# A decoder's second self attention on TensorE: a causal mask in four 64x64 matmuls, and a new order of the issue list

## The chip, the cores and the metric

The kernel runs on one core of one Trainium2 chip. The metric is the device time of one execution in microseconds; lower is better. A core has five engines that run their own instruction lists in order and meet at semaphores: TensorE (matmuls and transposes), VectorE, ScalarE, GpSimd and SyncE (which issues loads and stores).

## The reference

Two decoder layers over 64 sequences of 128 tokens of width 128, post-norm. Each layer is self attention, cross attention and a feed-forward part, each added to its input and normalised. The change touches only the second layer's self attention:

```python
qkv = x @ w_qkv                                   # 64 x 128 x 384
q, k, v = heads(q), heads(k), heads(v)            # 16 heads of 8
q, k = rope(q), rope(k)
scores = einsum('bhqd,bhkd->bhqk', q, k) * 8**-0.5
scores = where(tril, scores, finfo.min)           # causal mask
out = einsum('bhqk,bhkd->bhqd', softmax(scores), v)
x = layernorm(x + out.reshape(B, S, D) @ w_out)
```

## The kernel before

The stages run one after the other: windowed self attention of layer 0, cross attention of layer 0, its experts, then the second self attention (`attend_narrow`), then cross attention and the feed-forward part of layer 1. Constants and small copies for `attend_narrow`, the causal mask among them, are made at the end of the experts' stage.

`attend_narrow` works on one sequence at a time, in two units of eight heads. Every engine has a function `step(u)` that is run for each of the 128 units (and some steps ahead and behind), and each engine's list is written out by hand; no planner orders it. In step u TensorE works on several units and sequences at once. With i the sequence of unit u and j = 0 or 1 its half:

- t = u - 2 is the unit whose exponentials are turned (`turn_half(t, 0)` and `turn_half(t, 1)`, L1121: four transposes each, into banks W[0] and W[1]) and multiplied with the values (L1174, eight matmuls of 32 columns of the array, into W[3]).
- b = i + 1 is the sequence whose queries and keys are projected (L1132, in the step with j = 0; four weights, two of them the weights turned by a quarter for the rotation) and whose values are projected (L1145, with j = 1).
- a = i + 2 is the sequence whose x is turned (L1148, with j = 1), and o = i - 2 the one whose output is projected (L1143, with j = 1).
- u itself gets its mask (L1154: two matmuls of a 128x128 identity in bf16 with a 128 x 512 mask, one for each bank of the scores) and on top of it its scores (L1162: eight matmuls of 32 rows of the array). The masked scores of eight heads lie in two banks; there are two such pairs of banks, taken in turn.
- `turn_sums(u - 3)` (L1114) turns the inverse sums of a sequence, once in two steps (in those with j = 0).

fp32 matmuls appear as two passes in the profile, so four projections are x8 and eight values x16.

The order on TensorE in a step: `turn_half(t, 0)`; projections of b (j = 0) or output, values and transpose (j = 1); `turn_half(t, 1)`; mask; `turn_sums`; scores; values.

VectorE's order in a step with j = 0: copy of the first turned half (L1216); the rotation's two products of the projections (`spun`, L1226); a copy of the turned inverse sums (`invT`, L1233) and their product with the finished values (`oT`, L1236), which reads the bank W[3] that the next values overwrite; statistics of a coming sequence (L1262); the maximum of the scores of u (L1269). With j = 1: the copy, the reciprocal of the sums (L1221), sum and statistics of the output (L1243, L1245), copies of values and turned x (L1248, L1254), then the maximum (L1269). Two waits tie the lists:

```python
need(pe, oT_sb, (k - 1).done())    # TensorE, ahead of the values of sequence k
need(dve, proj_ps, b.done())       # VectorE, ahead of the products of the projections
```

ScalarE makes the eight exponentials of unit u - 1 with their sums (L1198), and after four of them copies the second turned half of unit u - 2 (L1194). GpSimd adds the rotation's products (L1286), spreads the queries under four masks (`Qm`, L1289, wanted by the scores) and does the layer norms. SyncE loads and stores.

Of the kernel before, what the change touches and what calls it, by code (L numbers as in the profile page):

```python
# [17 lines left out]
BF16 = mybir.dt.bfloat16  # L18
# [5 lines left out]
P = 128  # L24
# [50 lines left out]
def need(eng, sem, value):  # L75

    if not isinstance(value, int) or value > 0:
        eng.wait_ge(sem, value)
# [63 lines left out]
def allocate(K):  # L142

    K.SS = K.ctx.enter_context(K.nc.psum_tensor("psS", [P, 2048], F32))
    K.S = [K.SS[:, 0:1024], K.SS[:, 1024:2048]]
    K.T = K.ctx.enter_context(K.nc.psum_tensor("psT", [P, 1024], F32))
    K.W = [K.T[:, 0:512], K.T[:, 512:1024]] + [K.ctx.enter_context(K.nc.psum_tensor(f"psW{i}", [P, 512], F32))[:] for i in (2, 3)]
    K.pr = [K.sb(f"pr{i}", [P, 1024]) for i in range(4)]
    K.ident = K.sb("ident", [P, P])
    K.identb = K.sb("identb", [P, P], BF16)  # L150
    K.alibi = K.sb("alibi", [P, WH * 48])
    K.causal = K.sb("causal", [P, 4 * P], BF16)
    K.quadmask = K.sb("quadmask", [P, 4])
    K.rope = K.sb("rope", [P, 4 * P])
    K.unround = K.sb("unround", [P, 1])
    K.emptied = K.ctx.enter_context(K.nc.semaphore("emptied"))
    K.zeros = K.sb("zeros", [P, 2, P])

    K.blank = K.sb("blank", [P, BLANKS, ROW])
    K.half = K.sb("half", [P, 2])  # L160
    K.eps = K.sb("eps", [P, 1])
    K.Mself = K.sb("Mself", [P, WH * P])
    K.Nself = K.sb("Nself", [P, WH * P])
    K.Gram = K.sb("Gram", [P, 2 * P])
    K.wide = K.sb("wide", [P, 3, 4 * P])
    K.wideo = K.sb("wideo", [P, 4, P])
    K.xw = K.sb("xw", [P, 4, P])
    K.xb = K.sb("xb", [P, 2])
    K.rowb = K.sb("rowb", [P, 3, P])
    K.rw = K.sb("rw", [P, 6, P])  # L170
    K.gate = K.sb("gate", [P, EXPERTS])
    K.e1 = K.sb("e1", [P, EXPERTS + 1, HID])
    K.e2 = K.sb("e2", [P, EXPERTS + 1, HID])
    K.e3 = K.sb("e3", [P, EXPERTS + 1, 2, P])
    K.tg = K.sb("tg", [P, INNER], BF16)
    K.tu = K.sb("tu", [P, INNER], BF16)
    K.td = K.sb("td", [P, 4, P], BF16)
    K.tmean = K.sb("tmean", [P, 3])
    K.tstep = K.sb("tstep", [P, 3])
# [825 lines left out]
def attend_narrow(K, D, tag, x_dram, out_dram, nseq):  # L1005
# [4 lines left out]
    units, G, J = 2, 4, 4  # L1010
# [15 lines left out]
    with ExitStack() as ctx:  # L1026
# [3 lines left out]
        def sem(name):  # L1030
# [12 lines left out]
        qk = [sb(f"qk{i}", [P, 2 * P]) for i in range(ring)]  # L1043
        spun = [sb(f"spun{i}", [P, 2, 2 * P]) for i in range(2)]
        Qm = [sb(f"Qm{i}", [P, J * P]) for i in range(2)]
# [23 lines left out]
        shared_ps, proj_ps, S_ps, pT_ps, O_ps, inv_ps = (sem(n) for n in (  # L1069
            "shared_ps", "proj_ps", "S_ps", "pT_ps", "O_ps", "inv_ps"))  # L1070
# [5 lines left out]
        cleared, masked, eased, lnroot = sem("cleared"), sem("masked"), sem("eased"), sem("lnroot")  # L1076
# [6 lines left out]
        with nc.Block() as block:  # L1083
# [21 lines left out]
            @block.tensor  # L1105
            def _(pe):
                keep_awake(pe, W[3][:], K.ident[:], K.wide[:, 0, :], 8)
                pe.wait_ge(cleared, ring)

                def turn_sums(r):  # L1110
                    if r.live and r.slot % units == units - 1:
                        k = item(r)
                        need(pe, spread, k.done())
                        pe.transpose(W[3][:, P:2 * P], invx[k.slot % 2][:], K.ident[:]).then_inc(inv_ps, 1)  # L1114

                def turn_half(t, half):
                    if t.live:
                        need(pe, exped, t.done(2, half + 1))
                        need(pe, pT_sb[half], (t - 1).done())
                        for n in range(4):  # L1120
                            last = pe.transpose(W[half][:, n * P:(n + 1) * P],  # L1121
                                                pr[t.slot % 4][:, (4 * half + n) * P:(4 * half + n + 1) * P], K.ident[:])
                        last.then_inc(pT_ps, 1)

                def step(u):
                    t, j, i = u - 2, u.slot % units, item(u)
                    b, a = i + 1, i + 2
                    turn_half(t, 0)
                    if j == 0 and b.live:
                        need(pe, shared_sb, b.done())  # L1130
                        for n, w in enumerate((wq, wk, K.rw[:, 3, :], K.rw[:, 4, :])):
                            last = pe.matmul(W[2][:, n * P:(n + 1) * P], w, xT[b.slot][:], start=True, stop=True)  # L1132
                        last.then_inc(proj_ps, 1)
                    if j == units - 1 and bank(a):
                        o = i + (-behind)
                        last = None
                        if b.live:
                            need(pe, halves, b.done(2))
                        else:
                            need(pe, shared_sb, (a - 1).done())  # L1140
                        if o.live:
                            need(pe, oT_sb, o.done())
                            last = pe.matmul(W[2][:, 0:P], oT[o.slot % 2][:], wout, start=True, stop=True)  # L1143
                        if b.live:
                            last = pe.matmul(W[2][:, P:2 * P], xT[b.slot][:], wv, start=True, stop=True)  # L1145
                        if a.live:
                            need(pe, pnormed, a.done())
                            last = pe.transpose(W[2][:, 2 * P:3 * P], x[a.slot][:], K.ident[:])  # L1148
                        last.then_inc(shared_ps, 1)
                    turn_half(t, 1)  # L1150
                    if u.live:
                        need(pe, exped, (u - 2).done(2))
                        for half in range(2):
                            pe.matmul(K.S[u.slot % 2][:, 512 * half:512 * half + 512], K.identb[:], K.causal[:],  # L1154
                                      start=True, stop=False)
                    turn_sums(u - 3)
                    if u.live:
                        need(pe, masked, i.done())
                        for m in range(J):
                            for half in range(2):  # L1160
                                g = 2 * j + half
                                last = pe.matmul(K.S[u.slot % 2][:, 512 * half + m * P:512 * half + (m + 1) * P],  # L1162
                                                 Qm[i.slot % 2][rows(g), m * P:(m + 1) * P], qk[i.slot][rows(g), P:2 * P],
                                                 start=False, stop=(m == J - 1))
                                if m == J - 1:
                                    last.then_inc(S_ps, 1)
                    if t.live:
                        k, tj = item(t), t.slot % units
                        need(pe, pT_sb[0], t.done())
                        need(pe, pT_sb[1], t.done())  # L1170
                        need(pe, oT_sb, (k - 1).done())
                        for n, (g, m) in enumerate(heads(tj)):
                            h = J * g + m
                            last = pe.matmul(W[3][rows(m), 0:P], Vx[k.slot][:, 32 * h:32 * h + 32],  # L1174
                                             pT[t.slot % 2][:, n * P:(n + 1) * P], start=(g == 0), stop=(g == G - 1))
                            if n >= 4:
                                last.then_inc(O_ps, 1)
                pipeline(pe, step, uring, ucount, *span)
                keep_awake(pe, K.S[0][:, 0:512], K.ident[:], K.wide[:, 0, :], 5)

# [591 lines left out]
def experts_sparse(K, D, tag, routed, nseq):  # L1772
# [16 lines left out]
    with ExitStack() as ctx:  # L1789
# [44 lines left out]
        ob = [sb(f"ob{i}", [P, P]) for i in range(ring)]  # L1834

        tern, ternq = ([K.pr[t][:, half * INNER:(half + 1) * INNER] for t in range(3)] for half in range(2))
        causal, ones = K.pr[3][:, 0:P], K.pr[3][:, P:2 * P]
        tabs, tsc = sb("tabs", [P, 3]), sb("tsc", [P, 3])
        late_in, totals, mean_ps, ternary = sem("late_in"), sem("totals"), sem("mean_ps"), sem("ternary")
        consts_in = sem("consts_in")  # L1840
# [24 lines left out]
        with nc.Block() as block:  # L1865
# [149 lines left out]
            def _(dve):  # L2015
# [123 lines left out]
                for t in range(2):  # L2139
# [1 line left out]
                    r = K.rw[:, 3 + t, :].rearrange("p (h a d) -> p h a d", h=NH, a=2)  # L2141
                    dve.tensor_scalar(r[:, :, 0, :], w[:, :, 1, :], -1.0, None, ALU.mult)
                    dve.tensor_copy(r[:, :, 1, :], w[:, :, 0, :])
                for h in range(4):
                    dve.tensor_copy(K.causal[:, h * P:(h + 1) * P], causal)
                dve.wait_ge(mean_ps, 1)
                dve.tensor_scalar(K.tmean[:], W[0][:, 0:3], 1.0 / (INNER * P), 1e-5, ALU.mult, ALU.max).then_inc(ternary, 1)
                dve.wait_ge(ternary, 1)
# [42 lines left out]
def constants(nseq):  # L2191

    f = np.float32
# [18 lines left out]
        "c_token": (3 * (P * np.arange(nseq)[None, :] + q)).astype(np.uint32),  # L2212
        "c_spare": np.stack([3 * P * nseq + P * np.arange(BLANKS)[None, :] + q, 0 * q + np.zeros((1, BLANKS))], 2).reshape(
            P, -1).astype(np.uint32),
        "c_causal": np.where(rel > 0, f(-255 * 2.0 ** 120), f(0)).astype(f),
        "c_quadmask": (np.arange(P)[:, None] % 32 // HD == np.arange(4)[None, :]).astype(f),
        "c_rope": np.ascontiguousarray(np.concatenate([spin[0] * gain, spin[0], spin[1] * gain, spin[1]], 1)),
    }
# [47 lines left out]
```

## Time and profile before

| | |
|---|---|
| median of 3 runs | 2693.22 us (2688.72 to 2694.6) |
| the profiled execution | 2684.88 us |
| its span, first to last instruction | 2683.1 us |
| mean granted TensorE clock | 0.982 |
| TensorE matmuls busy | 2533.4 us (94%) |
| VectorE, ScalarE, GpSimd busy | 1849.0 us (69%), 1735.0 us (65%), 1396.8 us (52%) |
| scores of the second self attention | first start 1586.8 us, last 2085.1 us |

Times are microseconds from the start of the span. A line of the timeline merges like instructions that follow one another: start, time from the first start to the last end, engine, source line, operation, output <- input, shapes, and how many. Ends of matmuls are modelled and overlap what follows, so the distance from one start to the next is the useful figure.

### The profile page before, as it was taken

To read this page: it belongs to the slowest core of one execution; us is meant where nothing else is said; L and a number is where in the kernel's file an instruction comes from. 1 tells how busy PE (TensorE), PEld (TensorE's weight loads), DVE (VectorE), ACT (ScalarE), POOL (GpSimd) and SP (SyncE) were. 2 spreads that over 40 slices of the span, in tenths; PEclk is the share of its full clock that TensorE was granted. 3 is DMA by queue.
4 is the path that set the end of the run, shared out by engine and by line. 5 is a ranking of instruction groups with operands and counts; after the bars stand their busy time and mean duration, and the time that the engine had idled before them with its cause. 6 is when DMAs were issued, how large, how long until landed. Compare 5 with 4: busy or idle time off the path is not lost. (4 is left out here: it accounts for less than half of the span.)

```text
span 2683.1 us, 96176 instructions
## 1 busy us (share of the span) xinstructions
PE 2533.4 (94%) x30044; PEld 2012.6 (75%) x30045; DVE 1849.0 (69%) x5434; ACT 1735.0 (65%) x6375; POOL 1396.8 (52%) x2914
## 2 busy tenths in 40 slices
PE   7999999999999999798789999999999899999995
PEld 6888888577777777487667768888888688888883
DVE  4555655588888888574334448888888488888886
ACT  4666666355555555313556638888888688888883
POOL 2333333233444433166774447777777266666664
PEclk9999999899999999899999989999999999999998
DMA  5332322211111111123332211111111111111110
GB/s 155 102 89 81 88 81 67 65 49 47 49 48 48 49 48 44 38 84 87 78 79 68 65 49 50 50 51 49 53 48 41 33 31 31 31 31 31 31 28 11
DMA packets 270161, 151.37 MB, mean 56 GB/s; under 512 B 51776, under 2 KB 263744, under 8 KB 270016
## 3 DMA queue, kind: packets, MB, share of 16 engines
q1 hardware_dynamic: 261312, 131.57, 18.2%
q0 software_dynamic: 8704, 17.97, 1.9%
q8 instruction: 78, 1.28, 0.2%
q14 instruction: 67, 0.55, 0.1%
HBM read 92.52 MB, written 48.51 MB: 53 GB/s over the span
## 5 line engine op out<-in xcount | busy, mean ns | idle before, releaser
L1198 ACT ACTIVATE pr<-psS,small 128x128 f32<-128x128 f32 x1024 | 365.8, 382 | 95.9 <-DVE small L1269 93.8
L1637 DVE TENSOR_REDUCE small<-psS 128x2 f32<-128x496 f32 x512 | 321.3, 669 | 89.0 <-PE psS L1501 87.7
L1589 ACT ACTIVATE pr<-psT 120x512 f32<-120x512 f32 (+1 forms) x384 | 215.0, 595 | 136.6 <-PE psT L1497 124.1
L1485 PE MATMUL psT<-cross_Qm,cross_xf 32*120 32x512 f32 (+1 forms) x768 | 291.6, 640 | 0.5 <-ACT pr L1589 0.2
L1198 ACT ACTIVATION_READ_ACCUMULATOR pr<-psS,small 128x1 f32 x1024 | 225.7, 220 | 0.0
L1490 PE MATMUL psS<-cross_xf,cross_Qm 32*128 32x248 f32 x1024 | 207.3, 426 | 1.1 <-DVE small L1637 0.8
L1269 DVE TENSOR_REDUCE small<-psS 128x8 f32<-128x1024 f32 x128 | 156.7, 1224 | 60.4 <-PE psS L1162 60.2
L2126 DVE SCALAR_TENSOR_TENSOR experts_bgh<-experts_bth,psS 128x256 f32<-128x256 f32 x144 | 60.6, 421 | 198.8 <-ACT experts_bth L1998 198.8
L2186 POOL DMA_INDIRECT results<-experts_ob,experts_xb x144 | 138.5, 962 | 112.7 <-ACT experts_ob L2006 97.1
L965 POOL TENSOR_SCALAR pr<-pr,small 128x120 f32<-128x120 f32 x512 | 179.1, 366 | 21.0 <-DVE small L919 21.0
L823 ACT ACTIVATE pr<-psS,small 128x120 f32<-128x120 f32 x512 | 178.7, 390 | 5.0 <-DVE small L938 5.0
L1501 PE MATMUL psS<-cross_xf,cross_Qm 32*128 32x248 f32 x1024 | 180.4, 374 | 0.0
L491 ACT ACTIVATE pr<-pr,small 128x48 f32<-128x48 f32 x512 | 166.8, 331 | 2.9 <-DVE small L558 2.9
L1121 PE MATMUL psT<-ident,pr 128*128 128x128 f32 x1024 | 161.8, 281 | 0.2
L1162 PEld LDWEIGHTS psS<-self_qk,self_Qm 32*128 32x128 f32 x2048 | 125.7, 188 | 45.9 <-issue 45.9
L2177 POOL DMA_INDIRECT slots<-routed_x,experts_idx x128 | 123.2, 963 | 66.4 <-issue 38.1
L477 ACT COPY self_Y<-psW 128x512 f32<-128x512 f32 x128 | 68.7, 589 | 127.2 <-PE psW L462 127.2
L1162 PE MATMUL psS<-self_qk,self_Qm 32*128 32x128 f32 x2048 | 150.3, 285 | 0.0
L1485 PE MATMUL psS<-cross_Qm,cross_xf 32*120 32x512 f32 (+1 forms) x256 | 143.9, 642 | 0.0
L1516 PEld LDWEIGHTS psW<-pr,cross_Vx 120*32 120x32 f32 (+1 forms) x4096 | 104.0, 109 | 52.8 <-issue 51.9
L590 POOL TENSOR_TENSOR small<-small,eps 128x1 f32<-128x1 f32 x64 | 12.1, 190 | 249.4 <-DVE small L524 249.4
L1589 ACT ACTIVATE pr<-psS 120x512 f32<-120x512 f32 (+1 forms) x128 | 76.1, 595 | 99.0 <-PE psT L1497 99.0
(331 smaller groups left out, 8084.6 us busy)
## 6 DMA issues: line engine op xcount, KB each, us to landing
self_parts<-results SPq DMA_DIRECT2D x64, 192.0 KB, 2.4
slots<-blank SPq DMA_DIRECT2D x18, 520.0 KB, 4.5
experts_xb<-slots SPq DMA_DIRECT2D x144, 65.0 KB, 2.0
self_near<-in_x SPq DMA_DIRECT2D x128, 64.0 KB, 1.9
between<-self_xo SPq DMA_DIRECT2D x128, 64.0 KB, 1.6
cross_x<-between SPq DMA_DIRECT2D x128, 64.0 KB, 1.8
cross_res<-between SPq DMA_DIRECT2D x128, 64.0 KB, 1.8
self_x<-in_x SPq DMA_DIRECT2D x64, 64.0 KB, 1.8
```

Of the source, the lines that this page charges most:

```text
L491: last = act.activation(head(pr[e.slot], h), head(pr[e.slot], h), ACT.Exp, bias=nmax[e.slot % 2][:, h:h + 1], accum_out=tot[e.slot][:, h:h ...
L823: last = act.activation(pr[b.slot][:, i * P:i * P + CTX], S0[:, i * P:i * P + CTX], ACT.Exp, bias=nmax[b.slot % 2][:, i:i + 1], accum_out= ...
L965: last = pool.tensor_scalar(pr[w.slot][:, i * P:i * P + CTX], pr[w.slot][:, i * P:i * P + CTX], inv[w.slot][:, i:i + 1], 1.0, ALU.mult, AL ...
L1121: last = pe.transpose(W[half][:, n * P:(n + 1) * P], pr[t.slot % 4][:, (4 * half + n) * P:(4 * half + n + 1) * P], K.ident[:])
L1162: last = pe.matmul(K.S[u.slot % 2][:, 512 * half + m * P:512 * half + (m + 1) * P], Qm[i.slot % 2][rows(g), m * P:(m + 1) * P], qk[i.slot] ...
L1198: last = act.activation(pr[e.slot % 4][:, cols], K.S[e.slot % 2][:, cols], ACT.Exp, bias=nmax[e.slot % 4][:, n:n + 1], accum_out=tot[k.slo ...
L1269: dve.tensor_reduce(nmax[u.slot % 4][:], src, AX.X, ALU.max, negate=True).then_inc(maxed, 1)
L1485: pe.matmul(to[0:size, :], xf[t.slot][rows(g), every][:, places[ck]], Qm[t.slot][rows(g), :], start=True, stop=False)
L1490: pe.matmul(to[:, 0:CTX + P], Qm[c.slot][rows(g), P * j0:P * j0 + P], xf[c.slot][rows(g), every], start=True, stop=True)
L1501: pe.matmul(to[:, 256:256 + CTX + P], Qm[c.slot][rows(g), P * j0 + P:P * j0 + 2 * P], xf[c.slot][rows(g), every], start=True, stop=True).t ...
L1589: act.activation(PT[k][0:sizes[ck], 512 * n:512 * n + 512], T[turn[2 * r + n]][0:sizes[ck], :], ACT.Exp).then_inc(exped, 1)
L1637: dve.tensor_reduce(nmax[c.slot % 2][:, J * sg[n] + j0:J * sg[n] + j0 + 2], src, AX.X, ALU.max, negate=True).then_inc(maxed, 1)
```

## The change

The mask of a unit is made by four matmuls of a 64x64 identity in place of two of a 128x128 one: for each half of the queries (output rows) and each of the two banks, from the half of the array's rows with the same number as the bank. The constant is laid out for that. On TensorE both groups of transposes now open the step, then mask and scores, then projections or output, then `turn_sums`, then the values. The lists of the other engines in this stage are as they were.

```diff
-    K.causal = K.sb("causal", [P, 4 * P], BF16)
+    K.causal = K.sb("causal", [P, 2, 4 * P], BF16)
...
                     turn_half(t, 0)
+                    turn_half(t, 1)
+                    if u.live:
+
+                        for c in range(2):
+                            for half in range(2):
+                                own, queries = (slice(64 * n, 64 * n + 64) for n in (half, c))
+                                pe.matmul(K.S[u.slot % 2][queries, 512 * half:512 * half + 512], K.identb[own, own],
+                                          K.causal[own, c, :], start=True, stop=False)
+                    if u.live:
+                        need(pe, masked, i.done())
+                        for m in range(J):
+                            for half in range(2):
+                                g = 2 * j + half
+                                last = pe.matmul(K.S[u.slot % 2][:, 512 * half + m * P:512 * half + (m + 1) * P],
+                                                 Qm[i.slot % 2][rows(g), m * P:(m + 1) * P], qk[i.slot][rows(g), P:2 * P],
+                                                 start=False, stop=(m == J - 1))
+                                if m == J - 1:
+                                    last.then_inc(S_ps, 1)
                     if j == 0 and b.live:
                         need(pe, shared_sb, b.done())
                         for n, w in enumerate((wq, wk, K.rw[:, 3, :], K.rw[:, 4, :])):
...
                         last.then_inc(shared_ps, 1)
-                    turn_half(t, 1)
-                    if u.live:
-                        need(pe, exped, (u - 2).done(2))
-                        for half in range(2):
-                            pe.matmul(K.S[u.slot % 2][:, 512 * half:512 * half + 512], K.identb[:], K.causal[:],
-                                      start=True, stop=False)
                     turn_sums(u - 3)
-                    if u.live:
-                        need(pe, masked, i.done())
-                        for m in range(J):
...
                     if t.live:
                         k, tj = item(t), t.slot % units
                         need(pe, pT_sb[0], t.done())
...
-        causal, ones = K.pr[3][:, 0:P], K.pr[3][:, P:2 * P]
+        causal, ones = K.pr[3][:, 0:2 * P], K.pr[3][:, 2 * P:3 * P]
...
-                for h in range(4):
-                    dve.tensor_copy(K.causal[:, h * P:(h + 1) * P], causal)
+                for c in range(2):
+                    dve.tensor_copy(K.causal[:, c, :].rearrange("p (h k) -> p h k", h=4),
+                                    causal[:, c * P:(c + 1) * P].rearrange("p (h k) -> p h k", h=1).to_broadcast([P, 4, P]))
...
-        "c_causal": np.where(rel > 0, f(-255 * 2.0 ** 120), f(0)).astype(f),
+        "c_causal": np.tile(np.where(rel > 0, f(-255 * 2.0 ** 120), f(0)).astype(f).reshape(2, 64, P).swapaxes(0, 1).reshape(
+            64, 2 * P), (2, 1)),
```

## Rows read from the trace of the kernel before

**Rows 1.** Busy time by stretch (PE, PEld, DVE, ACT, POOL; granted clock, DMA), two stretches.

```profile
1800.00:1900.00 100.00, 100.00 (x1262) 81.00 (x1262) 80.80 (x206) 86.44 (x434) 75.30 (x142) 1.00 0.18 51
...
2085.00:2095.00 10.00, 6.82 (x82) 4.56 (x79) 5.44 (x16) 5.74 (x27) 3.49 (x7) 0.96 0.05 13
```

**Rows 2.** Waits: all engines, 1700 to 2000; TensorE alone, 1600 to 2080 (total, times, longest).

```profile
ACT pr L1198 <- DVE small L1269: 40.2, 68, 0.8
...
PE psW L1174 <- DVE self_oT L1236: 0.2, 1, 0.2
```

**Rows 3.** Timeline of TensorE over one sequence, from the odd step's first transposes.

```profile
1801.70 0.66 PE L1121 MATMUL psT<-ident,pr 128*128 128x128 f32 x4
...
1802.75 0.60 PE L1121 MATMUL psT<-ident,pr 128*128 128x128 f32 x4
1803.19 0.59 PE L1154 MATMUL psS<-causal,identb 128*128 128x512 bf16 x2
1803.71 1.16 PE L1162 MATMUL psS<-self_qk,self_Qm 32*128 32x128 f32 x16
...
1805.40 0.65 PE L1121 MATMUL psT<-ident,pr 128*128 128x128 f32 x4
1805.89 1.06 PE L1132 MATMUL psW<-self_xT,rw 128*128 128x128 f32 x8
1806.78 0.60 PE L1121 MATMUL psT<-ident,pr 128*128 128x128 f32 x4
1807.22 0.59 PE L1154 MATMUL psS<-causal,identb 128*128 128x512 bf16 x2
1807.65 0.27 PE L1114 MATMUL psW<-ident,self_invx 128*128 128x128 f32 x1
1807.85 1.16 PE L1162 MATMUL psS<-self_qk,self_Qm 32*128 32x128 f32 x16
1808.94 0.64 PE L1174 MATMUL psW<-self_pT,self_Vx 128*32 128x128 f32 x16
1809.52 0.66 PE L1121 MATMUL psT<-ident,pr 128*128 128x128 f32 x4
```

**Rows 4.** Timeline of VectorE in the even step of the same sequence.

```profile
1807.08 0.76 DVE L1226 TENSOR_TENSOR self_spun<-psW,rope 128x256 f32<-128x256 f32 x2 [0.30 <-PE psW L1132]
1807.96 0.29 DVE L1233 COPY self_invT<-psW 128x128 f32<-128x128 f32 x1
1808.36 0.29 DVE L1236 TENSOR_TENSOR self_oT<-psW,self_invT 128x128 f32<-128x128 f32 x1
1808.56 0.28 DVE L1262 BATCH_NORM_STATS2 small<-self_whole 128x6 f32<-128x128 f32 x1
1809.17 1.23 DVE L1269 TENSOR_REDUCE small<-psS 128x8 f32<-128x1024 f32 x1 [0.33 <-PE psS L1162]
```

**Rows 5.** Timeline of TensorE in the first cross attention, two row groups.

```profile
806.86 0.37 PE L1497 MATMUL psS<-cross_NB,cross_onesb 32*128 32x512 bf16 x1
806.87 0.37 PE L1497 MATMUL psT<-cross_NB,cross_onesb 32*128 32x512 bf16 x1
```

**Rows 6.** Timeline of all engines at the end of the second self attention.

```profile
2093.12 0.29 DVE L1236 TENSOR_TENSOR self_oT<-psW,self_invT 128x128 f32<-128x128 f32 x1
...
2093.56 0.46 PE L1143 MATMUL psW<-rw,self_oT 128*128 128x128 f32 x2 [0.94 <-DVE self_oT L1236]
```

**Rows 7.** Timeline of ScalarE after that maximum: first exponential, copy, end of the last.

```profile
1810.59 0.37 ACT L1198 ACTIVATE pr<-psS,small 128x128 f32<-128x128 f32 x1 [0.82 <-DVE small L1269]
...
1811.97 0.60 ACT L1194 COPY self_pT<-psT 128x512 f32<-128x512 f32 x1
...
1813.72 0.25 ACT L1198 ACTIVATION_READ_ACCUMULATOR pr<-psS,small 128x1 f32 x1
```

**Rows 8.** Timeline of GpSimd, the masked queries of that sequence.

```profile
1801.41 1.04 POOL L1289 TENSOR_TENSOR self_Qm<-self_qk,quadmask 128x512 f32<-128x512 f32 x1 [0.16 <-POOL self_qk L1286]
```

**Rows 9.** The mask's casts on VectorE, by source line (ns min, median, max; starts).

```profile
L2145 DVE CAST causal<-pr x4: 218/218/219, 1560.5 to 1560.9; 128x128 bf16<-128x128 f32 x4
```

More of the change, by code:

```diff
@@ L1149, in step @@
                         last.then_inc(shared_ps, 1)
-                    turn_half(t, 1)
-                    if u.live:
-                        need(pe, exped, (u - 2).done(2))
-                        for half in range(2):
-                            pe.matmul(K.S[u.slot % 2][:, 512 * half:512 * half + 512], K.identb[:], K.causal[:],
-                                      start=True, stop=False)
-                    turn_sums(u - 3)
-                    if u.live:
-                        need(pe, masked, i.done())
-                        for m in range(J):
[L1160 to L1166, printed above, removed]
+                    turn_sums(u - 3)
                     if t.live:
```

## Prediction

> **What bounds the stage now.** I read the page first for where the second self attention lies, then the busy time by stretch, the chain of waits, and the timeline of one sequence, engine by engine. The page gives the matmul engine as busy nearly everywhere; in 1800 to 1900 us it has work in flight for all 100 us at full clock [rows 1], so the stretch table alone says that TensorE sets the pace, and nothing of why. The waits say more: TensorE waited by name for another engine once, for 0.2 us, in 480 us of the stage, while ScalarE stood 40.2 us in 300 us waiting for the maximum of VectorE [rows 2]. So today every partner is ahead of TensorE, and the stage runs at the rate at which TensorE starts its own list.
>
> The timeline of one sequence [rows 3] gives that list. Starts, not durations, are what counts, since a matmul's modelled end overlaps the next. Call a step with j = 0 (the one with the projections) even and a step with j = 1 odd. The odd step runs from 1801.70 to 1805.40, 3.70 us; the even step from there to 1809.52, 4.12 us: 7.82 us a sequence. Pieces of it: first transposes to projections 0.49; projections 0.89; second transposes 0.44 (1806.78 to 1807.22); both mask matmuls 0.43 where a full-array transpose follows and 0.52 where the scores follow (1803.19 to 1803.71); sums 0.20 ahead of the scores; scores 1.09; values 0.58. The output block is 1802.75 less 1801.70 less 0.49, 0.56.
>
> The reader should see one more thing, on VectorE [rows 4]. Its own list is fixed: in the even step it takes the rotated projections (two products from 1807.08), copies the turned inverse sums (1807.96), makes oT (1808.36), counts a mean (1808.56) and only then takes the maximum of the scores (1809.17). At present the projections are issued ahead of the second transposes, mask, sums and scores, so VectorE has 1808.94 less 1805.89, 3.05 us, from the start of the projections to the values, which need oT (they overwrite the bank that oT reads). oT ends at 1808.65, 0.29 us ahead of the values. That is all the cover there is.
>
> **The change, part by part.** *Mask.* Two 128x128 bf16 matmuls of 512 columns, 0.43 us, become four of 64x64 in two row halves, two column halves and two banks. The trace has no 64x64 tile. Bounds: all four in the time of one, 0.22 us (half of 0.43), and all four in turn, 0.86 us. Nearest rows: two bf16 matmuls of 32 rows by 512 columns to two banks start 0.01 us apart [rows 5], so row groups run side by side; the values, 16 passes of 32 columns of the array in 0.58 us, are 0.036 us a pass [rows 3], against 0.11 us for a full-width pass (0.89 over 8 in the projections), so column groups do as well. I take 0.23.
>
> *Changes of array shape.* Mask to scores costs 0.09 us more than mask to sums (0.52 against 0.43), and sums to scores 0.20 where a transpose in a row takes 0.11: 0.09 again [rows 3]. I price each change of array shape at 0.09. The new order has two more a step: into the 64x64 mask, and from the scores to full-width work before the values. Against 0.20 saved on the mask that is 0.18 given back: near zero, so without the rest the edit would be worth little. The Trainium skill, "TensorEngine Tiling (Array Packing)", section Key Properties, says that a change of tiling mode, as opposed to a change of tile, drains the engine, which speaks against this order: by it each of the two new changes a step must be paid. At the row's 0.09 us these are 128 x 0.18 = 23 us by themselves, and none if a change were free; the rows, with 0.09 at two places, bear the rule out.
>
> *Projections behind the scores.* This is the large term. VectorE's list is not touched by the diff, so the rotated products still stand ahead of oT and of the maximum, but their input now comes last. What was hidden under transposes, mask, sums and scores lies open. Walk the new even step from its first transpose at 0: second transposes 0.49; mask 0.49 + 0.44 + 0.09 = 1.02; scores 1.02 + 0.23 + 0.09 = 1.34; projections 1.34 + 1.09 + about 0.06 for the change of shape not already in 1.09 = 2.49. From the start of the projections to the first rotated product is 1.19 (1805.89 to 1807.08): 3.68. Two products, 0.76 to the end of the second: inverse copy at 4.44 (in the rows 0.88, but there it may be waiting for the sums; now those are long done). oT 0.40 later, 4.84. From the start of oT to a matmul that waited for it the end of the stage shows 0.44 (oT at 2093.12, the output's matmul, idle for its sake, at 2093.56) [rows 6]. Values at 5.28, next step at 5.86. TensorE stands from 3.58 (projections 0.89, then sums 0.20) to 5.28. Cover was 3.05; the chain needs 1.19 + 0.76 + 0.40 + 0.44 = 2.79 and now has 0.89 + 0.20 = 1.09 of work to lie under: 1.70 us exposed.
>
> The odd step has no such chain: first transposes 0.49, second with a change 0.53, mask with a change 0.32, scores with a change 1.15, output block 0.56, change 0.09, values 0.58: 3.72. TensorE's path is 5.86 + 3.72 = 9.58 us a sequence.
>
> *What is late next.* The maximum of the even unit is queued on VectorE behind oT and the mean count: 4.84 + 0.20 + 0.28 = 5.32. From maximum to first exponential 1.42 (1809.17 to 1810.59), eight exponentials with a copy between 3.38 (to 1813.97) [rows 4, 7]: done at 10.12. The second transposes of the next even step, now moved ahead, need exactly these; they can't start before 10.12, and by TensorE's own path they would at 9.58 + 0.49 = 10.07. So the loop through ScalarE asks for 10.12 - 0.49 = 9.63 us, with nothing for the signal, a hair more than TensorE's path. I take 9.65. On ScalarE itself the late maximum holds up the exponentials and, between them, the copy of the second transposes of the odd unit, which the odd values need; these lie at 5.86 + 3.05 = 8.91, and the copy ends 1.98 after the first exponential (1812.57 less 1810.59), at 6.74 + 1.98 = 8.72, so nothing more is paid there.
>
> *Moved past.* The rotated product also feeds GpSimd's masked queries. Those ended at 1802.45 for scores at 1807.85 [rows 8, 3]: 5.4 us in hand, and the later product costs 1.3 of it (3.68 + 0.76 after scores at 1.34, against scores at 1807.85 just after the product's end). TensorE issues no DMA; SP's loads and stores follow GpSimd's norms, which shift with the period. *Constant.* Four casts of 0.22 us [rows 9] become two with 512 outputs each, and the constant's load doubles; both are in the stage before, behind its last experts, once: under 1 us.
>
> **Sum.** 9.65 - 7.82 = 1.83 us, in the even steps that have both projections ahead and an oT behind: units 4 to 124, 61 of them. 61 x 1.83 = 112 us. The profiled execution took 2684.9 us (2683.1 span and 1.8 around it), which gives 2797; the median of the runs shown is 8.3 above it, which gives 2805. I say 2800.
>
> Ends of this case. Low: changes of shape free (three of 0.06 to 0.09 off a step's path, and the loop loses 0.24) and the signal at nothing: about 9.35, 61 x 1.53 = 93, 2778. High: the column halves of the mask in turn, 0.43 instead of 0.23, twice a sequence: 9.58 + 0.40 = 9.98, 61 x 2.16 = 132 us, 2817 to 2825.
>
> **Rivals.**
> *Mask in turn.* No tile beside another: 0.86, 0.63 more twice a sequence, TensorE's path 10.84, 61 x 3.02 = 184 us, 2869 to 2877. For: no row shows row and column halves together. Against: each kind alone runs side by side [rows 3, 5]. Chance 0.08; column halves only, 2822, 0.10.
> *Faster: the oT chain stays hidden.* If the values did not have to stand for oT, TensorE would stay the bound and the step would only trade mask against changes of shape: at best 0.20 a unit, 128 x 0.20 = 26 us, 2659 to 2667. It decides at the point where oT is signalled before TensorE has issued projections and sums, 1.09 us after their start; the chain in the rows is 2.79. For: PE is the bound today. Against: every duration of the chain is in rows and the order of VectorE stays. Chance 0.05; with the changes of shape given back, within 0.2%: 0.02.
> *Clock.* TensorE now idles 1.7 us in 9.65. If the granted clock fell to 1.2 GHz for part of it, the 8 us of TensorE's work would stretch. At the end of the stage, with 6.82 of 10 us busy and a stand of 0.94 us among the gaps, the clock stayed at 0.96 [rows 1, 6]. Were it half for a tenth of the time, 0.8 us a sequence, 49 us more: 2850. Chance 0.05.
>
> Forecast as summed: 0.70. Range 2770 to 2845: it leaves out the mask in turn, the faster case and part of the clock case. Faster or slower is meant beyond 0.2%, some 5 us, about what a measurement of this kernel tells from no change: slower 0.93, same 0.02, faster 0.05.
>
> **What would show it.** In the profile after: values waiting for oT some 1.5 us in every even step (about 61 times, some 100 us in all); the first rotated product starting only after the scores; the even maximum delayed, and ScalarE's wait for it grown; a sequence at 9.6 us, odd steps still near 3.7; second transposes of even steps at times waiting for exponentials; the four mask matmuls starting within 0.05 us of each other. Wrong if TensorE shows no named wait in this stage, if the period stays near 7.8, or if the mask's four starts lie 0.2 us apart.

## The result

| | before | after |
|---|---|---|
| median of 8 runs each | 2690.95 us (2686.85 to 2695.55) | 2820.95 us (2816.28 to 2827.32) |
| the profiled execution | 2684.88 us | 2818.91 us |
| its span | 2683.1 us | 2817.1 us |
| mean granted clock | 0.982 | 0.976 |

The change makes the kernel 4.85% slower: ratio 1.0485, 95% interval 1.047 to 1.05. That is 130 us between the medians; 112 were forecast.

The timeline of TensorE in the changed kernel, one sequence from the odd step's transposes to the next odd step's, answers to [rows 3]. Most line numbers have moved: transposes L1121, mask L1135, scores L1142, projections L1150, output L1161, turned sums L1114, values L1176.

```profile
1802.24 1.09 PE L1121 MATMUL psT<-ident,pr 128*128 128x128 f32 x8
1803.26 0.41 PE L1135 MATMUL psS<-causal,identb 64*64 64x512 bf16 x4
1803.60 1.16 PE L1142 MATMUL psS<-self_qk,self_Qm 32*128 32x128 f32 x16
1804.69 0.49 PE L1161 MATMUL psW<-rw,self_oT 128*128 128x128 f32 x2
1805.02 0.39 PE L1163 MATMUL psW<-rw,self_xT 128*128 128x128 f32 x2
1805.24 0.27 PE L1166 MATMUL psW<-ident,self_x 128*128 128x128 f32 x1
1805.44 0.64 PE L1176 MATMUL psW<-self_pT,self_Vx 128*32 128x128 f32 x16
1806.02 1.34 PE L1121 MATMUL psT<-ident,pr 128*128 128x128 f32 x8
1807.29 0.41 PE L1135 MATMUL psS<-causal,identb 64*64 64x512 bf16 x4
1807.63 1.16 PE L1142 MATMUL psS<-self_qk,self_Qm 32*128 32x128 f32 x16
1808.72 1.16 PE L1150 MATMUL psW<-self_xT,rw 128*128 128x128 f32 x8
1809.71 0.27 PE L1114 MATMUL psW<-ident,self_invx 128*128 128x128 f32 x1
1811.41 0.64 PE L1176 MATMUL psW<-self_pT,self_Vx 128*32 128x128 f32 x16 [1.42 <-DVE self_oT L1238]
1811.98 1.09 PE L1121 MATMUL psT<-ident,pr 128*128 128x128 f32 x8
```

The odd step takes 3.78 us and the even one 5.96, 9.74 where it was 7.82. Most of the loss stands in one line: the values of the even step start 1.70 us after the turned sums, where in the odd step they start 0.20 after a transpose; 1.42 of it is a named wait for oT. Next comes the even step's row of transposes, 1.27 us to the mask where the odd step has 1.02.

VectorE in the same even step, which answers to [rows 4]: the products wait 1.56 us for the projections, then everything follows in the old order, and the maximum comes last, 4 us after its scores were issued.

```profile
1809.91 0.76 DVE L1228 TENSOR_TENSOR self_spun<-psW,rope 128x256 f32<-128x256 f32 x2 [1.56 <-PE psW L1150]
1810.59 0.28 DVE L1235 COPY self_invT<-psW 128x128 f32<-128x128 f32 x1
1810.97 0.29 DVE L1238 TENSOR_TENSOR self_oT<-psW,self_invT 128x128 f32<-128x128 f32 x1
1811.18 0.28 DVE L1264 BATCH_NORM_STATS2 small<-self_whole 128x6 f32<-128x128 f32 x1
1811.65 1.23 DVE L1271 TENSOR_REDUCE small<-psS 128x8 f32<-128x1024 f32 x1 [0.19 <-DVE small L1264]
```

The waits of all engines from 1700 to 2000 us (total, times, longest) answer to [rows 2]: ScalarE's wait for the maximum has doubled, and VectorE now waits for TensorE in both steps.

```profile
ACT pr L1200 <- DVE small L1271: 79.7, 54, 1.8
...
DVE self_y L1245 <- PE psW L1166: 49.3, 30, 1.8
DVE self_spun L1228 <- PE psW L1150: 47.7, 31, 1.6
PE psW L1176 <- DVE self_oT L1238: 45.8, 31, 1.5
...
PEld psT L1121 <- ACT pr L1200: 8.0, 30, 0.4
```

The last row is the second loop of the prediction: the weight loads of the second transposes stand for the exponentials, some 0.27 us, in 30 of 31 even steps. Once around that loop, from the weights of the second transposes over the exponentials that follow the maximum of 1811.65 to the same weights a sequence later:

```profile
1806.70 0.42 PEld L1121 LDWEIGHTS psT<-ident,pr 128*128 128x128 f32 x4 [0.27 <-ACT pr L1200]
...
1812.99 0.37 ACT L1200 ACTIVATE pr<-psS,small 128x128 f32<-128x128 f32 x1 [1.82 <-DVE small L1271]
...
1816.13 0.25 ACT L1200 ACTIVATION_READ_ACCUMULATOR pr<-psS,small 128x1 f32 x1
1816.43 0.42 PEld L1121 LDWEIGHTS psT<-ident,pr 128*128 128x128 f32 x4 [0.25 <-ACT pr L1200]
```

Over the whole stage the values wait 89.8 us for oT, 61 times; before it was 0.2 us once. The busy share of TensorE from 1800 to 1900 us [rows 1] falls from 100 to 83.45 us:

```profile
1800.00:1900.00 100.00, 83.45 (x1037) 62.91 (x1036) 64.14 (x166) 69.15 (x349) 61.10 (x114) 1.00 0.14 40
```

Of the 134.0 us by which the span grew, 126.9 lie between the first and the last scores (1586.8 to 2085.1 before, 1590.3 to 2215.5 after). 5.7 us were there when the stage began: its first transpose is at 1584.96 instead of 1579.27, and VectorE's first instruction after the last expert at 1563.80 instead of 1558.24, which nothing in the change touches; runs of one kernel differ by as much. 1.4 us are left for the rest: from there to the first scores 2.2 us less than before, behind the last scores 3.6 more.

### The profile page after: what moved, and what is told of

Its sections match the earlier page's. It is cut to its first block and busy times, and to the rows that moved or that the text cites. A ratio compares the mean times of both kernels' runs of the same rounds, so it can differ in the third digit from the quotient of the medians.

```text
span 2817.1 us, 96686 instructions
## 1 busy us (share of the span) xinstructions
PE 2574.8 (91%) x30300; PEld 2018.7 (72%) x30301; DVE 1844.9 (65%) x5432; ACT 1734.9 (62%) x6375; POOL 1398.4 (50%) x2914
## 5 line engine op out<-in xcount | busy, mean ns | idle before, releaser
L1176 PE MATMUL psW<-self_pT,self_Vx 128*32 128x128 f32 x2048 | 84.2, 282 | 93.6 <-DVE self_oT L1238 89.8
L1121 PE MATMUL psT<-ident,pr 128*128 128x128 f32 x1024 | 154.7, 287 | 2.8 <-ACT pr L1200 0.6
L1142 PE MATMUL psS<-self_qk,self_Qm 32*128 32x128 f32 x2048 | 150.9, 286 | 1.3 <-POOL self_Qm L1291 1.3
L1142 PEld LDWEIGHTS psS<-self_qk,self_Qm 32*128 32x128 f32 x2048 | 126.2, 189 | 31.3 <-issue 29.7
L1121 PEld LDWEIGHTS psT<-ident,pr 128*128 128x128 f32 x1024 | 111.3, 143 | 41.9 <-issue 26.3
```

The costliest lines, as they stand in the source:

```text
L1121: last = pe.transpose(W[half][:, n * P:(n + 1) * P], pr[t.slot % 4][:, (4 * half + n) * P:(4 * half + n + 1) * P], K.ident[:])
```

## The experiments

Each is stated against the kernel before, run on the same chip. The period given is the mean from one unit's scores to the scores two units on, over 51 sequences of the stage's loop; it is 7.83 us in the kernel before and 9.87 in the changed one.

### The mask alone

```diff
                     turn_half(t, 1)
                     if u.live:
-                        need(pe, exped, (u - 2).done(2))
-                        for half in range(2):
-                            pe.matmul(K.S[u.slot % 2][:, 512 * half:512 * half + 512], K.identb[:], K.causal[:],
-                                      start=True, stop=False)
+                        for c in range(2):
+                            for half in range(2):
+                                own, queries = (slice(64 * n, 64 * n + 64) for n in (half, c))
+                                pe.matmul(K.S[u.slot % 2][queries, 512 * half:512 * half + 512], K.identb[own, own],
+                                          K.causal[own, c, :], start=True, stop=False)
```

The mask's constant is laid out as in the change. The wait for exponentials that goes is for the same ones that the second transposes, just ahead, wait for.

> The kernel before with only the mask changed: four 64x64 matmuls, in the old order. My theory (the order on TensorE against VectorE's unchanged list costs the time, the mask next to nothing): 2691 us, within 8 of the kernel before; four mask starts within 0.02 us, no wait of TensorE for oT. Rival (changes of array shape, or the small mask itself, cost the time): slower than before by 50 us or more. Rival (the mask is a true gain hidden by the order): 26 us faster, 2665.

Measured: 2694.27 us beside 2695.73, ratio 1.0003 (0.999 to 1.0015). No difference; period 7.86. Its timeline on TensorE, an odd and an even step from the second transposes to the scores:

```profile
1803.58 0.60 PE L1121 MATMUL psT<-ident,pr 128*128 128x128 f32 x4
1804.11 0.41 PE L1155 MATMUL psS<-causal,identb 64*64 64x512 bf16 x4
1804.45 1.16 PE L1163 MATMUL psS<-self_qk,self_Qm 32*128 32x128 f32 x16
...
1807.50 0.60 PE L1121 MATMUL psT<-ident,pr 128*128 128x128 f32 x4
1808.03 0.41 PE L1155 MATMUL psS<-causal,identb 64*64 64x512 bf16 x4
1808.37 0.33 PE L1114 MATMUL psW<-ident,self_invx 128*128 128x128 f32 x1
1808.63 1.16 PE L1163 MATMUL psS<-self_qk,self_Qm 32*128 32x128 f32 x16
```

One of the four mask matmuls takes 0.40 us by itself and all four 0.41, so they run side by side. From the transposes to the mask it is now 0.53 instead of 0.44, from mask to scores 0.34 instead of 0.52: 0.87 against 0.96, a gain of 0.09 in the odd step. In the even step the sums stand between, and the array changes shape into the mask, out of it and into the scores: 0.53 + 0.34 + 0.26 = 1.13 against 0.44 + 0.43 + 0.20 = 1.07. The two steps nearly cancel: the period is 0.03 us longer.

### The order alone

```diff
                     turn_half(t, 0)
                     turn_half(t, 1)
                     if u.live:
-                        for c in range(2):
-                            for half in range(2):
-                                own, queries = (slice(64 * n, 64 * n + 64) for n in (half, c))
-                                pe.matmul(K.S[u.slot % 2][queries, 512 * half:512 * half + 512], K.identb[own, own],
-                                          K.causal[own, c, :], start=True, stop=False)
+                        for half in range(2):
+                            pe.matmul(K.S[u.slot % 2][:, 512 * half:512 * half + 512], K.identb[:], K.causal[:],
+                                      start=True, stop=False)
```

> The changed kernel with the old mask (two 128x128 matmuls): only the order is changed. My theory: as slow as the whole change, 2821 us within 8, with the values waiting for oT in about 60 even steps. Rival (array shapes or the small mask cost the time): back near 2691.

Measured: 2830.64 us (four runs, 2820.28 to 2841.78), ratio 1.0492 (1.0449 to 1.0535): all of the loss, against 1.0485 of the whole change. The values wait by name for oT in 46 even steps from 1600 to 2080 us. The median lies 2 us above the range that was expected: two of the runs take 2820 and 2821 us at a mean clock of 0.980, the other two 2840 and 2842 at 0.970 and 0.968 (last section). The first two alone are 125 us above the kernel before. So the order costs the time, and the mask and its two added changes of shape cost nothing that shows.

### oT ahead of the products

Against the changed kernel, TensorE's list and then VectorE's:

```diff
+                    turn_sums(u - 3)
                     if j == 0 and b.live:
                         need(pe, shared_sb, b.done())
...
-                    turn_sums(u - 3)
...
-                    if j == 0 and b.live:
-                        need(dve, proj_ps, b.done())
...
                     r = u - 3
...
                         dve.tensor_tensor(oT[k.slot % 2][:], W[3][:, 0:P], invT[k.slot % 2][:], ALU.mult).then_inc(oT_sb, 1)
+                    if j == 0 and b.live:
+                        need(dve, proj_ps, b.done())
...
```

> The changed kernel, but the sums are turned ahead of the projections and VectorE makes the inverse copy and oT ahead of the rotated products; the maximum stays behind the products. My theory (two loops of nearly one length hang on the late products: TensorE's values through oT, and ScalarE's exponentials through the maximum): the named wait for oT, 88 us, goes, but the loop through maximum and exponentials holds the period at about 9.4 us, so only 15 to 35 us come back, 2786 to 2806; the second transposes then wait for exponentials. Rival (the wait for oT alone is the cost): 90 to 110 us come back, 2711 to 2731.

Measured: 2788.36 us, ratio 1.0345 (1.0321 to 1.0368), period 9.26. The wait for oT is gone from the list of TensorE's waits, and of 130 us 38 have come back, by the ratios (1.0485 less 1.0345, times 2691); by the plain times 33. Where does TensorE stand now? The waits of this kernel from 1600 to 2080 us, first TensorE's matmuls, then its weight loads:

```profile
PE psW L1176 <- issue: 37.1, 50, 1.0
...
PEld psT L1121 <- ACT pr L1200: 24.2, 79, 0.7
```

The second row is the loop through the exponentials, as expected. The first has no name in the profile ("issue"), in the odd steps ahead of the values. ScalarE's timeline gives a partner: its copy of the second transposes, which these values need, lies behind four late exponentials and ends 0.10 us ahead of the values at 1808.85.

```profile
1806.77 0.37 ACT L1200 ACTIVATE pr<-psS,small 128x128 f32<-128x128 f32 x1 [2.18 <-DVE small L1271]
...
1808.15 0.60 ACT L1196 COPY self_pT<-psT 128x512 f32<-128x512 f32 x1
```

Freeing one of the two loops leaves the other: late products, late maximum, late exponentials. The rival, that the 88 us of named wait were the cost, would have 2711 to 2731.

### The maximum ahead of the products

Against the changed kernel, VectorE's list; the five lines of the maximum move as one:

```diff
+                    if u.live:
+                        need(dve, S_ps, u.done(2))
...
                     if j == 0 and b.live:
                         need(dve, proj_ps, b.done())
...
-                    if u.live:
-                        need(dve, S_ps, u.done(2))
...
                     if q.live and j == 0:
+                        dve.tensor_copy(junk[:], K.half[:, 0:1])
                         dve.bn_aggr(pmv[q.slot % 2][:], pstats[q.slot % 2][:]).then_inc(pmeaned, 1)
```

> The changed kernel, but VectorE takes the maximum of the scores ahead of the rotated products and of the output's sum; oT stays behind the products. One tiny copy is added to VectorE's list, under 0.1 us a sequence. My theory (two loops): the exponentials are early, but the values still wait for oT, so the period stays at 9.5 to 9.7 us and 5 to 20 us come back, 2801 to 2816. Rival (the late maximum alone is the cost): 90 us or more come back, 2731 or less.

Measured: 2819.86 us, ratio 1.0462 (1.0436 to 1.0489), so nothing or next to nothing came back; expected were 5 to 20 us. The mechanism stood: the second transposes hardly wait for exponentials any more (0.4 us in one step), and the values wait 74.0 us for oT in 48 even steps from 1600 to 2080 us. The median period is 9.66, as expected; the mean, 9.80, holds steps some 1.5 us longer, in which the granted clock fell (last section). The profile has eight of these, 12 us, about what the time lies above the middle of what was expected.

### Both

The sums go ahead of the projections on TensorE, as two experiments back, and the tiny copy stands on VectorE, as in the last one. The rest of VectorE's list:

```diff
-                    if j == 0 and b.live:
-                        need(dve, proj_ps, b.done())
...
                         dve.tensor_tensor(oT[k.slot % 2][:], W[3][:, 0:P], invT[k.slot % 2][:], ALU.mult).then_inc(oT_sb, 1)
+                    if u.live:
+                        need(dve, S_ps, u.done(2))
...
+                    if j == 0 and b.live:
+                        need(dve, proj_ps, b.done())
...
-                    if u.live:
-                        need(dve, S_ps, u.done(2))
...
```

> The changed kernel with both moves on VectorE: inverse copy and oT, then the maximum, then the rotated products (sums turned ahead of the projections; one tiny copy added to VectorE's list). My theory (two loops, each enough to hold the time): with both freed TensorE sets the pace again at about 8.05 us a sequence, two changes of array shape a step more than before, 2698 to 2715 us. Rival (something else of the order costs, such as array shapes at several tenths of a us): 2740 or more. Rival (order free once VectorE follows): 2691 or less.

Measured: 2707.67 us, ratio 1.004 (1.0024 to 1.0056), period 8.06: 120 of 130 us are back, where the two moves alone gave 38 and 6 by their ratios. The two waits are not added but run side by side: with one freed, the other still holds 92 or 124 of the 130 us. TensorE has no named wait for oT left, and its timeline is what it issues:

```profile
1804.10 1.09 PE L1121 MATMUL psT<-ident,pr 128*128 128x128 f32 x8
1805.12 0.41 PE L1135 MATMUL psS<-causal,identb 64*64 64x512 bf16 x4
...
1807.88 1.09 PE L1121 MATMUL psT<-ident,pr 128*128 128x128 f32 x8
```

The odd step is 3.78 us, as in the changed kernel. What is left, 0.23 us a sequence over the kernel before, is close to what the rows of an odd step add up to, taken twice: 0.09 into the mask, 0.11 behind the scores (in the changed kernel the output's two passes take 0.33 to the next start, the two that follow 0.22) and 0.09 into the values, less the 0.18 that the smaller mask saves (0.34 instead of 0.52). So it is the added changes of shape, less the mask's gain. The Trainium skill, "TensorEngine Tiling (Array Packing)", section Key Properties, has every change of tiling mode drain the engine: with the waits gone the rows agree, at about 0.1 us for one (0.53 against 0.44 into the mask, 0.20 from a transpose to the values against 0.11 to a further transpose).

### Like shapes together

On VectorE, invT and oT stand ahead of the products and the maximum last. TensorE's list against the changed kernel:

```diff
                     turn_half(t, 0)
                     turn_half(t, 1)
-                    if u.live:
-
-                        for c in range(2):
...
+                    turn_sums(u - 3)
                     if j == 0 and b.live:
                         need(pe, shared_sb, b.done())
...
                         last.then_inc(shared_ps, 1)
-                    turn_sums(u - 3)
+                    if u.live:
+
+                        for c in range(2):
...
```

> A candidate that keeps work of one array shape together: both groups of transposes, sums, projections or output, then the four mask matmuls, scores, values; VectorE makes the inverse copy and oT ahead of the rotated products. My theory: TensorE's own list is 7.7 us a sequence against 7.8 before, one change of array shape a step more than before and a smaller mask, 2680 to 2691 us, if the second transposes don't wait for exponentials. Rival (the small mask and the order of shapes make no difference): as before, 2691. Rival (both transposes first hold up TensorE on the exponentials): 2700 or more.

Measured: 2705.54 us, ratio 1.0034 (1.0023 to 1.0046), period 8.01. My number missed; the second rival was right. The weight loads of the transposes wait for ScalarE, 31.1 us in 113 steps from 1600 to 2080 us:

```profile
PEld psT L1121 <- ACT pr L1200: 31.1, 113, 0.4
```

With the projections between the second transposes and the scores, the loop from transposes over scores, maximum and exponentials back to the transposes is longer than TensorE's list. I had added up TensorE's list and not that loop.

### The changed kernel, written out

```diff
-        span = (-4 * units, 2 * ring * units, (nseq - 3) // ring * ring * units, (nseq + behind + 2) * units)
+        span = (-4 * units, 14 * ring * units, (nseq - 3) // ring * ring * units, (nseq + behind + 2) * units)
```

> The changed kernel with 112 of its units written out instead of 16, so that one pass of the loop is left. The profile of the changed kernel has 9.49 us a sequence in the part written out and 9.7 to 9.9 in the loop. My theory (waits in the loop compare with a register's value and cost more where a chain lies open, such as copy to oT): 9.5 us throughout, about 48 x 0.3 = 14 us faster than the changed kernel, 2800 to 2812. Rival (one slow step at the loop's entry puts ScalarE behind for good, whatever the code): the period turns to 9.7 or more after any such step, and the time stays at 2815 to 2827.

Measured: 2808.28 us, ratio 1.0419 (1.0398 to 1.044) against 1.0485: 13 us by the times, 18 by the ratios; period 9.51 instead of 9.87. The rival falls too: a step of 6.07 instead of 5.72 us in the part written out is followed at once by sequences of 9.50 again, and in the kernel with the order alone the period turns from 9.68 to 9.82 or more just where its loop begins, without a slow step there (its first sequence in the loop has 10.02, with a step of 5.91 instead of 5.81). VectorE and ScalarE in an even step of the kernel written out:

```profile
1807.84 0.28 DVE L1264 BATCH_NORM_STATS2 small<-self_whole 128x6 f32<-128x128 f32 x1
1808.16 1.23 DVE L1271 TENSOR_REDUCE small<-psS 128x8 f32<-128x1024 f32 x1
...
1809.42 0.37 ACT L1200 ACTIVATE pr<-psS,small 128x128 f32<-128x128 f32 x1 [1.33 <-DVE small L1271]
```

From the count to the maximum it is 0.32 us, in the loop 0.47 (1811.18 to 1811.65), with a named wait of VectorE for its own earlier instruction; from the maximum to the first exponential 1.26, in the loop 1.34 (1811.65 to 1812.99). Together that is 0.23, the difference between 9.50 us a sequence here and 9.73 in the sequence shown of the changed kernel. So the loop makes the open chain longer than the same work written out. The trace of the changed kernel shows what stands there: at the line of the waits (L78) VectorE's sequencer runs register instructions, one between the count and the maximum and 429 in the stage.

```profile
L78 DVEq ALU_OP  x1: 40/40/40, 1811.5 to 1811.5; - x1
L78 DVEq EVENT_SEMAPHORE  x1: 21/21/21, 1811.6 to 1811.6; - x1
...
L78 DVEq ALU_OP  x429: 40/40/45, 1671.1 to 2176.0; - x143
```

Written out, the waits of the stage have none on VectorE or ScalarE, in the one pass of the loop that is left neither, and its sequences take 9.50 as well. That these instructions are the reason is argued from where they stand; no run changed them by themselves.

### The mask with the sums ahead of it

Against the mask alone:

```diff
                     turn_half(t, 1)
+                    turn_sums(u - 3)
                     if u.live:
                         for c in range(2):
...
-                    turn_sums(u - 3)
                     if u.live:
                         need(pe, masked, i.done())
```

> The kernel before with the four 64x64 mask matmuls, and the sums turned ahead of the mask instead of between mask and scores (so that the array keeps its full shape for one piece more); all else in the old order. My theory (with TensorE's issue as the bound, only its own list counts): from the rows of the mask alone, an odd step is 0.09 us shorter than before (3.58 against 3.67), and an even step loses a change of array shape as well, about 4.0 us against 4.13; 0.15 to 0.2 us a sequence, 8 to 13 us faster than the kernel before, 2683 to 2688 beside its 2696. Rival (ScalarE's exponentials or VectorE's oT hold the period as soon as TensorE's list gets shorter): within 4 us of the kernel before.

Measured: 2682.46 us beside 2693.7, ratio 0.9961 (0.9946 to 0.9977): the fastest version of all, 11 us faster than the kernel before. Period 7.68. An even step:

```profile
1806.38 0.60 PE L1121 MATMUL psT<-ident,pr 128*128 128x128 f32 x4
1806.81 0.27 PE L1114 MATMUL psW<-ident,self_invx 128*128 128x128 f32 x1
1807.02 0.41 PE L1156 MATMUL psS<-causal,identb 64*64 64x512 bf16 x4
1807.36 1.16 PE L1163 MATMUL psS<-self_qk,self_Qm 32*128 32x128 f32 x16
```

From transposes to scores 0.98 us, against 1.07 before and 1.13 with the mask alone. Only the place of the sums differs from the mask alone: the mask's gain was there all along, and a full-shape transpose between mask and scores ate it.

## Why the prediction held, and where it was off

*The bound and its loss.* Confirmed: TensorE's list set the pace, and what set it after was VectorE's unchanged order. The order alone gives the loss, and with VectorE's order adapted 120 of 130 us return.

*Mask and shapes.* Taken: four at 0.23 plus 0.09 to leave, 0.32; measured 0.34. Into the mask 0.09; measured 0.09 to 0.10. After the scores I put 0.06 ahead of the projections; they start 1.09 us after the scores, with nothing added, and 0.10 comes one piece later (projections to sums 0.99, not 0.89).

*The chain of the even step.* Projections to products 1.19 taken, 1.19 measured (1808.72 to 1809.91). Products to copy 0.76, measured 0.68. Copy to oT 0.40, measured 0.38 in this sequence. oT to values 0.44 and 0.44. TensorE's own path, 9.58, is at most the 9.50 of the stage written out.

*The loop through ScalarE.* Here a size failed: "I take 9.65". In the stage's loop the second transposes stand for the exponentials and the mean period is 9.87, so ScalarE's loop and not TensorE's path is the bound there. The sequence shown takes 9.73 from one even step's weights for the second transposes to the next (1806.70 to 1816.43). Three pieces were taken too small: the count to the maximum at 0.28, measured 0.47; the second transposes to the mask at 0.53, measured 0.59 from their weights; and from the last exponential to those weights nothing, measured 0.05. Three were taken too large: products to copy (above), the maximum to the first exponential at 1.42, measured 1.34, and the scores to the projections at 1.15, measured 1.09. That these nearly cancel is luck: written out, where count and maximum cost less, the same kernel has 9.50. There too the exponentials end 0.05 us ahead of the weights of the second transposes, so the runs do not tell whether that loop or TensorE's path sets the 9.50. The 0.28 is the count's own duration; what follows it is hidden in the row of before under a wait for scores.

In the profile the stage lost 126.9 us where the sum had 112. Of these 15 us, 52 sequences of the loop at 9.87 - 9.65 = 0.22 us make 11 (some 3 of them the two stretches at a lower clock); the other 4 lie mainly in the first and last sequences, which the sum took as unchanged.

*The rivals.* The faster case and the mask in turn are out: the wait for oT stands in 61 steps, and the four masks in 0.41 us. The measured 2821 us lies where the sum had put the column halves in turn, 2817 to 2825, but the number alone fits: the four masks start within 0.01 us. The clock case happened on a small scale, two stretches of 3.4 us in the profile, not as a tenth of the time; other profiles with the wait have eight of them, or none.

## What to carry to other kernels

When work is moved in one engine's list, walk the lists of its partners with it: an unchanged in-order partner turns a moved input into a wait for everything queued behind it, here a product ahead of both oT and the maximum. A named wait is not the price: look for the second loop that is as long, and free both before judging a move. Group work of one array shape, but follow the loop over the other engines to its end before counting on TensorE's list alone.

## What the runs showed of the hardware

*Four tiles side by side.* Four 64x64 bf16 matmuls of 512 columns, two row halves to two banks and two column halves, take 0.41 us together where one takes 0.40; they start within 0.01 us.

*The clock after a gap.* In the changed kernel the granted clock fell now and then behind a wait for oT. Busy time from 1660 to 1680 us (third number from the end is the clock), and TensorE's timeline:

```profile
1660.00:1670.00 10.00, 8.58 (x111) 6.64 (x109) 6.46 (x17) 7.11 (x38) 6.35 (x12) 1.00 0.15 41
1670.00:1680.00 10.00, 8.48 (x89) 6.24 (x90) 5.53 (x15) 6.02 (x31) 5.09 (x11) 0.83 0.14 41
```

```profile
1672.55 1.06 PE L1176 MATMUL psW<-self_pT,self_Vx 128*32 128x128 f32 x16 [1.52 <-DVE self_oT L1238]
1673.54 1.97 PE L1121 MATMUL psT<-ident,pr 128*128 128x128 f32 x8
```

Behind the wait of 1.52 us the values take 0.99 to the next start instead of 0.57 and the eight transposes 1.89 instead of 1.02: the granted clock is 0.50 from 1673 to 1676 us, the lower level, 1.2 GHz, for 3.4 us in all, and about 1.5 us are lost. It happened twice in this profile's loop (steps of 7.33 and 7.26 us) though the wait stands in every even step; in the kernel before no step past the first sequences is longer than its like by more than 0.3 us. With the order alone and with the maximum first, where the values wait for oT 1.44 and 1.54 us on average, the profiles have eight such steps each: with the order alone the last seven are four sequences apart, with the maximum first all are eight apart. Written out, where they wait 1.43 us, there is none past the first sequences. What decides between none, two and eight wasn't tried.
